# Linear attention: two tiles' key-value products inside the experts' tail, zeroing that waits for one clear, bias additions paced by keys

### Which function is being tuned?

```python
# x: 2500 x 256, float32
x = x + L0_gnn(layernorm(x)) + L0_mix(layernorm(x))
x = x + L0_ffn(layernorm(x))              # shared expert + 8 routed experts, top 2
xn = layernorm(x)
x = x + L1_gnn(xn) + L1_mix(xn)           # L1_mix is the linear attention
x = x + L1_ffn(layernorm(x))

def L1_mix(x, w_qkv, w_out, b_out):       # 8 heads of 64
    q, k, v = split(x @ w_qkv.T, 3)       # each 2500 x 512, by heads
    k, v = instance_norm(k), instance_norm(v)     # over the 64 columns of a head
    dots = einsum('bhnd,bhne->bhde', k, v)
    out = einsum('bhnd,bhde->bhne', q, dots) / N
    return out @ w_out.T + b_out
```

### What does the change do?

Three things. The products `kv(0)` and `kv(1)` are issued in the experts' block, between the transposes of blocks 2 and 3, into banks 0 to 3; blocks 3 and 4 of the transposes use banks 4, 7 and 5, 6. The product with zeros waits for the clearing of `zero` alone; the wait for `DT` goes to VectorE ahead of its first write there. Each of GpSimd's bias additions waits for the keys of the same tile.

```diff
+        KV_AHEAD = 2
...
-            TURNED = ((0, 1), (6, 7), (2, 3), (4, 5))
+            TURNED = ((0, 1), (6, 7), (2, 3), (4, 7), (5, 6))
...
-                    return bank[TURNED[b % 4][h]][:, :]
+                    return bank[TURNED[b][h]][:, :]
...
                         for b in range(NB):
                             if b == 2:
                                 pe.wait_ge(s_yf, WT + NB * WT)
-                            if b >= 4:
-                                pe.wait_ge(s_free, (b - 3) * CB)
+                            if b == 3:
+                                pe.wait_ge(s_free, 3 * CB)
+                                pe.wait_ge(s_centred, 1)
+                                for t in range(KV_AHEAD):
+                                    for half in range(2):
+                                        for c in range(CB):
+                                            last = pe.matmul(bank[2 * t + half][:, :], XT[:, c, t * P:(t + 1) * P], la_wc[:, c, half * W:(half + 1) * W],
+                                                             start=c == 0, stop=c == CB - 1)
+                                    last.then_inc(s_kv, 1)
                             pe.wait_ge(s_norm, (b + 1) * WT)
...
                         for t in range(T):
+                            pool.wait_ge(s_k, t + 1)
                             pool.tensor_tensor(X[:, t, :], X[:, t, :], bb[:, :], ALU.add).then_inc(s_bias, 1)
...
-                        pe.wait_ge(s_centred, 1)
-                        pe.wait_ge(s_z, 2)
+                        pe.wait_ge(s_z, 1)
                         pe.matmul(bank[4][:, :], zero[:, :], wc[:, 0, 0:W], start=True, stop=False, skip_group_check=True)
...
-                        for t in range(DEEP - 1):
-                            kv(t)
                         for t in range(T):
                             if t + DEEP - 1 < T:
                                 kv(t + DEEP - 1)
...
                         dve.wait_ge(s_use, T)
+                        dve.wait_ge(s_z, 2)
```

More of the change, by code:

```diff
@@ L1826, in experts_stage @@
             lg, top8, ix = sorted_logits
-            la_wc, la_wm, s_la, s_centred = la_weights
+            la_wc, la_wm, s_la, s_centred, s_kv = la_weights
             s_c, s_w = arrived["biases"], arrived["weights"]
@@ L2207, in _, with linear_attention_stage @@
                             normalise(t)
-        def linear_attention_stage(weights, s_centred, sage):
+        def linear_attention_stage(weights, s_kv, sage):
             wc, wq, wo = weights
@@ L2219, in linear_attention_stage @@
             KV = [(0, 1), (2, 3), (5, 6)]
+            assert KV_AHEAD == DEEP - 1 and I == W
             OB, TB = 4, 4
             tmp = ExitStack()
-            s_sq, s_ss, s_rt, s_ch, s_v, s_kv = sem("la_square"), sem("la_sums"), sem("la_root"), sem("la_chain"), sem("la_v"), sem("la_kv")
+            s_sq, s_ss, s_rt, s_ch, s_v = sem("la_square"), sem("la_sums"), sem("la_root"), sem("la_chain"), sem("la_v")
             s_k, s_use, s_z, s_dt, s_r, s_rc, s_f = sem("la_k"), sem("la_used"), sem("la_zero"), sem("la_dots"), sem("la_r"), sem("la_r_copied"), sem("la_map_copied")
@@ L2694, in graph_network @@
         s_sage = sem("sg_weights")
-        s_la, s_centred = sem("la_weights"), sem("la_centred")
+        s_la, s_centred, s_kv = sem("la_weights"), sem("la_centred"), sem("la_kv")
         with ExitStack() as part:
@@ L2726, in graph_network @@
                     + [(sg_gbc[:, n, :], a[f"L1_gnn_{x}"].rearrange("(h p) -> p h", p=P), s_sage) for n, x in enumerate(("gamma", "beta"))])
-            experts_stage((w1, w2, b1r, b2, sorted_logits), {"biases": s_bias, "weights": s_weights}, (la_wc, la_wm, s_la, s_centred))
-        linear_attention_stage((la_wc, la_wq, la_wo), s_centred, (sg_w, sg_gb, sg_sf, sg_gbc, la_bb, s_sage))
+            experts_stage((w1, w2, b1r, b2, sorted_logits), {"biases": s_bias, "weights": s_weights}, (la_wc, la_wm, s_la, s_centred, s_kv))
+        linear_attention_stage((la_wc, la_wq, la_wo), s_kv, (sg_w, sg_gb, sg_sf, sg_gbc, la_bb, s_sage))
         recycle()
```

### What does the profiler show before the change?

The page is one execution under the profiler, slowest core; times in us unless marked ns, Lnnn a source line. Parts: engine busy times, 40 slices in busy tenths (PEclk is TensorE's granted clock), DMA queues, the critical chain, the costliest instruction groups (busy, mean ns, idle before and its releaser), DMA issues. The chain is left out here.

```text
span 1800.2 us, 31297 instructions
## 1 busy us (share of the span) xinstructions
PE 1665.9 (93%) x9423; PEld 1091.6 (61%) x9424; DVE 965.4 (54%) x2822; ACT 669.0 (37%) x1358; POOL 236.0 (13%) x290
## 2 busy tenths in 40 slices
PE   6889999998799999998898999999997989998988
PEld 5344556666567223333675899999864558644657
DVE  8999999996478662344501000000146864346952
ACT  3123455771034675664312343444322432101220
POOL 2000000002010006600052000000065001400103
PEclk9999999998999999999799999999997989999989
DMA  3001122228450000000515113112130002140001
GB/s 86 0 15 59 59 89 89 119 119 249 128 164 1 1 1 0 1 1 1 200 70 184 52 65 111 67 64 67 64 91 27 1 1 98 59 146 29 1 1 61
DMA packets 86412, 118.88 MB, mean 66 GB/s; under 512 B 6789, under 2 KB 72511, under 8 KB 86177
## 3 DMA queue, kind: packets, MB, share of 16 engines
q1 hardware_dynamic: 80992, 106.53, 17.6%
q0 software_dynamic: 3936, 10.37, 1.8%
q10 hardware_dynamic: 1376, 0.66, 0.1%
HBM read 70.66 MB, written 46.87 MB: 65 GB/s over the span
## 5 line engine op out<-in xcount | busy, mean ns | idle before, releaser
L814 PE MATMUL bank<-onehot_key,onehot_low 128*128 128x320 bf16 x1304 | 223.4, 301 | 20.3 <-DVE onehot_low L607 13.3
L603 DVE TENSOR_SCALAR onehot_key<-iota_keys,edge_keys 128x640 bf16<-128x640 f16 x652 | 230.6, 381 | 8.9 <-PE bank L814 4.4
L2044 ACT ACTIVATE hidden<-bank,b_cols 128x128 f32<-128x128 f32 x344 | 126.3, 367 | 178.2 <-PE bank L1971 154.6
L814 PEld LDWEIGHTS bank<-onehot_key,onehot_low 128*128 128x128 bf16 x1304 | 99.3, 98 | 133.3 <-DVE onehot_key L603 64.5
L2125 DVE TENSOR_TENSOR slot_columns<-bank,b_rows 128x256 f32 x43 | 18.3, 425 | 290.1 <-PE bank L1977 290.1
L1971 PEld LDWEIGHTS bank<-slot_columns,w 128*128 128x128 f32 x1376 | 162.7, 194 | 5.6 <-issue 3.4
L1971 PE MATMUL bank<-slot_columns,w 128*128 x1376 | 163.1, 277 | 3.2 <-issue 3.2
L1977 PE MATMUL bank<-w,hidden 128*128 128x256 f32 x688 | 155.6, 379 | 0.0
L1977 PEld LDWEIGHTS bank<-w,hidden 128*128 128x128 f32 x688 | 127.4, 190 | 15.5
L680 ACT ACTIVATE edge_low_shifted<-edge_low,window_offset 128x631 f32 x81 | 66.6, 823 | 177.7 <-DVE onehot_low L607 175.9
L1761 ACT ACTIVATE XT<-bank 128x512 f32<-128x512 f32 x160 | 84.5, 602 | 60.9 <-PE bank L1689 60.9
(11 more groups left out here) (521 smaller groups left out, 2733.3 us busy)
## 6 DMA issues: line engine op xcount, KB each, us to landing
AT_dram<-at_strip SPq DMA_DIRECT2D x20, 640.0 KB, 4.1
A_dram<-a_strips SPq DMA_DIRECT2D x20, 640.0 KB, 3.0
sg_strip<-AT_dram SPq DMA_DIRECT2D x20, 640.0 KB, 3.9
back_strip<-A_dram SPq DMA_DIRECT2D x24, 480.0 KB, 5.6
w<-in_L_ffn_W1p SPq DMA_DIRECT2D x8, 1024.0 KB, 5.2
w<-in_L_ffn_W2p SPq DMA_DIRECT2D x8, 1024.0 KB, 7.7
slot_rows<-ty_zero SPq DMA_DIRECT2D x1, 6144.0 KB, 24.0
slot_columns<-slot_rows SPq DMA_DIRECT2D x12, 512.0 KB, 9.0
```

Source lines behind the costliest of these rows:

```text
L603: dve.tensor_scalar(ohk[:, q, :], ioh[:, :], key[:, ds(chunk(n, offset, q), 1)], None, ALU.is_equal).then_inc(s_key[q], 1)
L814: last = pe.matmul(bank[2 * (x % 2) + h][:, 0:HB], ohl[q // 2][:, :, q % 2], ohk[:, q, h * HB:(h + 1) * HB], start=False, stop=q == Q - 1, ...
L2044: act.activation(hid[:, f, 0:P], bank[f % 4][:, 0:P], ACT.Gelu, bias=b1[:, ds((e + 1) * FB + f, 1)]).then_inc(s_rg, 1)
```

### How long did it take before?

| what | value |
|---|---|
| median of 3 runs (lowest to highest) | 1801.67 us (1796.14 to 1802.28) |
| the profiled execution: its time, its span | 1801.96 us, 1800.2 us |
| granted TensorE clock, mean | 0.967 |
| 1352 to 1378 us: PE busy, granted clock | 16.06 us, 0.70 |
| 1378 to 1400 us: PE busy, granted clock | 19.21 us, 0.89 |
| 1400 to 1440 us: PE busy, granted clock | 40.00 us, 1.00 |
| first six copies into `XT` (L2062) | 1367.71 to 1370.73 us |
| GpSimd's 20 bias additions (L2254) | 1375.78 to 1389.46 us, 13.7 us busy |
| squares of the first tile (L2335) start | 1382.22 us |
| wait of the first gram product for keys | 2.79 us |

### Did it help?

The kernel needs nearly the same time, 0.49% less.

The changed kernel took 1788.33 us (median of 5 runs, 1786.84 to 1791.61); the kernel before, with two more runs beside its three, 1797.51 us (1796.14 to 1802.28). The ratio is 0.9951, with a 95% interval of 0.9929 to 0.9973: 4.9 to 12.8 us less. A second comparison, on one chip with 12 runs of the changed kernel (median 1790.66) and 35 of the one before (median 1796.21, 1789.33 to 1804.11), gave 0.9967 (0.9951 to 0.9984), which is 5.9 us less (2.9 to 8.8). The forecast was 1796.5 us, 5.2 less than the 1801.67 known then.

A forecast was written before the change was run, and what follows sets the result against it. One serial passage, from the experts' last transposes to the first keys, was taken to bound the kernel where the change acts. About 3.5 us plus 1.7 gave 5.2 us off 1801.67: 1796.5 us, range 1791.5 to 1801.5.

The forecast's parts named there:

- the point of departure: Whole kernel: the time before the change, 1801.67 us, from which the forecast took a gain of 5.2 us.
- what moves the first gram product moves the end of the program: From the first key-gram product on, TensorE was taken to run almost without a break, about 4.3 us a tile.
- the earlier first gram product: First key-gram product, at 1391.84 us before: forecast at 1388 to 1389 us, a gain of about 3.5 us.
- the fourth tile's key-value products: Eight halves behind TensorE's wait for the keys: 3.60 us instead of 5.29, a gain of 1.7 us.
- one passage: Experts' last transposes, end of that block, first key-value products and first keys, taken as one serial passage that bounds the kernel.
- Half clock in the moved products: 16 halves of key-value products from the sixth copy, out of an idle stretch: 5.29 + 3.60 = 8.9 us, ending at 1379.7.
- The transposes behind them: Experts' 16 transposes after the moved products: at full clock, about 2.1 us instead of 3.68.
- The worst case: TensorE at half clock through moved products (13.8 us) and transposes (3.68): first gram product 5 us later than before, 1807 us.
- The paced additions cost nothing: GpSimd's paced addition, about 0.7 us, falls beside the 1.2 us reduction, undisturbed by such additions: no cost.

### Why the forecast time was wrong, and how far the gain was right

- **The main cause.** In the kernel before, GpSimd's 20 bias additions ran back to back for 13.7 us and kept VectorE from one operation on 16 columns, on the way to the first keys: it took 4.90 us (4.68 in a second execution) and ended with the additions. The first keys came late, and TensorE waited 2.6 to 2.8 us for them. With each addition waiting for the keys of its tile the operation takes 0.17 us. The stage that the change touches, from the sixth copy into `XT` to the last gram product, took 100.7 and 102.4 us in two executions before, and 97.3 and 97.4 after: 3.3 to 5.1 us less. With the pacing alone put into the kernel before it took 98.0, which is 2.7 to 4.4 us of that. In whole-kernel time the pacing is resolved only beside the moved products: taken out of the changed kernel it cost 6.8 us (1790.66 to 1797.46 us, on one chip), put alone into the kernel before it gained 1.1 us with an interval from 4.7 faster to 2.5 slower (ratio 0.9994, 0.9974 to 1.0014). Only the kernels with paced additions and moved products were resolved as faster than the kernel before.
- **The step that failed was the point of departure.** The forecast took 5.2 us from 1801.67, the median of three runs. With two more runs the same kernel has 1797.51, and later series of 35, 12 and 23 runs gave 1796.21, 1797.93 and 1799.02. Of the 8.2 us between the forecast 1796.5 and the measured 1788.33, 4.2 are the start (1801.67 to 1797.51). From 1797.51 the same forecast would have been 1792.3, and its range of five microseconds either way would have held 1788.33. In the larger comparison 1796.21 - 5.2 = 1791.0 is what the changed kernel takes (1790.66).
- **The rest of the miss lies in what the forecast put at nothing.** It said that what moves the first gram product moves the end of the program, and so left all work outside the stage as it was. The other 4.0 us are what the kernel gained beyond the forecast 5.2: the medians lie 9.2 us apart (by the ratio 8.8, with an interval of 4.9 to 12.8), while the stage gave only 3.3 to 5.1. In the two executions profiled first, 7.4 us more came behind the stage and 1.1 ahead of it. In the larger comparison the gain is 5.9 us (2.9 to 8.8). That 5.2 lies in both intervals is in part luck, for it was forecast from the stage alone.
- **The products behind the wait were sized from one execution.** The forecast sum had 3.5 us for the earlier first gram product, and that was right: counted from the sixth copy it came 3.3 to 3.5 us earlier (21.1 us before, 17.7 to 17.8 after). It had 1.7 us more for the fourth tile's key-value products, behind TensorE's wait for the first keys, running at full speed again (5.29 to 3.60 us). In a second execution of the kernel before they took 3.60 us as it was, behind the same wait. That term is 0 in one execution and 1.7 in the other.
- **The split within the passage was not forecast.** Late keys, moved products and earlier zeroing were summed as one passage. The runs split it: the stage takes 98.0 us with pacing alone, 97.6 with the product with zeros waiting for one clear as well, and 97.3 to 97.4 with the moved products too. Where pacing has taken the wait for the first keys away, moving the products saves the stage a few tenths. Without pacing, the moved products left the stage at 101.2 us and the kernel at 1797.46: no gain, as nine of VectorE's small operations then took 0.60 to 0.80 us each beside the additions.
- **Half clock in the moved products.** The forecast priced the moved products (16 halves in the trace, two to a float32 product) at 8.9 us, as TensorE comes out of an idle stretch; they took 10.0, where 7.2 would be full speed. The transposes behind them took 1.91 where 2.1 was said. So the half clock changed places: before, it fell on the transposes (3.68 us) and the product with zeros (2.05 us, 1.12 after). The worst case, half clock throughout the moved products (13.8 us), did not come.
- **What lies behind the stage.** From the last gram product to the end the same work took 319.5 to 319.6 us in four executions, 325.4 in three, 327.0 in one, by where TensorE's half clock fell: the products of the query, key and value weights in the slice stage took 2.84 us in the four and 5.3 to 5.4 in the others. The last gram product already tells which it will be: its granted clock was 0.66 to 0.70 in the four, 0.51 to 0.53 in the three and 1.00 in the one. With paced additions and moved products the time was 319.5 to 319.6 three times out of three, with paced additions alone or with the earlier zeroing 325.4 twice out of two; but with moved products and no pacing it was 325.4 too, and the kernel before had 319.5 once. So neither part brings it alone, and why it comes so was not shown; letting the product with zeros wait for both clears again was meant to move the last gram product by half a microsecond, and moved it by only 0.1 to 0.2. The whole times point to a worth of the two parts together: ratios to the kernel before of 0.9967 and 0.9969 with both, 0.9994 and 0.9993 with unmoved products, medians 4 to 5 us apart, though the intervals overlap. How much of the 5.9 us is the stage (3.3 to 5.1 by the traces) and how much this, stays open.
- **The paced additions cost nothing,** as forecast: about 0.73 us each, beside a reduction that took 1.21 to 1.22 us with or without them.

The Trainium skill ("SBUF — State Buffer", section "SBUF: two separate sides") says that VectorE and GpSimd share a pair of ports, which some VectorE operations need, among them those with two inputs from SBUF when GpSimd reads SBUF too; whichever of the two engines starts first then has the pair alone for its whole instruction. The kernel with moved products and unpaced additions agrees in part: most of VectorE's small operations fell into the additions' beat, about 0.65 us against 0.69, but three took 0.17 to 0.36 us beside the same additions. The hold of 4.90 us goes beyond that rule: it lasted through about seven additions (4.90 / 0.68), and no run here shows why the operation got no turn between them.

### What carries over to other kernels?

When VectorE has short operations on SBUF to do on the path, GpSimd's work that is off the path can be spread by letting each piece wait for VectorE's result of the same tile: look for a tiny operation that takes microseconds and ends with the neighbour's series. A stage is best compared between two of its own landmarks, over more than one execution, and a forecast of half a per cent needs a start from more runs than three. Half-clock stretches far behind a change can cost more in one execution than in another by more than the change itself saves (7.4 us against 3.3 to 5.1 here); they are to be kept apart from it before it is judged.

### What was not expected of the hardware?

Back-to-back additions of GpSimd did two different things to VectorE: one operation held for 4.7 to 4.9 us to the very end of the series, in both executions of the kernel before, and an alternation of about 0.65 us an operation, with three operations let through at 0.17 to 0.36 us, when the series began 1.8 us before VectorE's first such operation instead of 8.8 and 9.1. The granted clock in a window of the slice stage was 0.98 or 0.93 for the same instructions, in code that no variant touched. The time behind the last gram product took one of three sizes, 319.5 to 319.6, 325.4 and 327.0 us, and each went with one level of the granted clock in that product: 0.66 to 0.70, 0.51 to 0.53 and 1.00.
